# Masked cross-attention: weights times values in float32 by four 32-column tiles, and evictions of the turned weights by two engines in turn

## The chip, the cores and the metric

The kernel runs on 1 core of one Trainium2 chip. The metric is the device time of one execution in microseconds. The kernel before took 1824.59 us (median of 3 runs, 1823.38 to 1826.69). One core has five engines that run their own instruction streams and meet at semaphores: TensorE (matrix products, PE in the views, with its weight loads as PEld), VectorE (DVE), ScalarE (ACT), GpSimd (POOL) and SyncE (SP), which here only issues DMAs.

## The reference, cut to what matters

A two-layer network over x (4 batches, 128 rows, 512 columns) and a context of 2048 rows for each batch. Each layer adds cross-attention, self-attention and a feed-forward part to x. The change lies in the cross-attention of the second layer, with 16 heads of 32 columns and a mask over the 2048 keys:

```python
qh = (q @ Wq.T).reshape(B, Sq, H, d).transpose(0, 2, 1, 3)
kh = (k @ Wk.T).reshape(B, -1, H, d).transpose(0, 2, 1, 3)
vh = (v @ Wv.T).reshape(B, -1, H, d).transpose(0, 2, 1, 3)
scores = jnp.einsum('bhqd,bhkd->bhqk', qh, kh)
scores = jnp.where(mask[:, None, :, :], jnp.float32(-1000000000.0), scores) * scale
attn = jax.nn.softmax(scores, axis=-1)
out = jnp.einsum('bhqk,bhkd->bhqd', attn, vh)
out = out.transpose(0, 2, 1, 3).reshape(B, Sq, Hd)
return out @ Wo.T
```

All is float32. The kernel makes large products either in plain float32, where one matmul leaves two records of weight load and product in the trace, or from operands that are split into a rounded high part and the rest (type float32r), where one product becomes several single-record matmuls.

## The kernel before, in words

The order of all work is written out by hand: every engine has one function per stage, and the engines wait for each other's counts on semaphores. The masked cross-attention (`cross_pe`, `cross_act`, `cross_dve`, `cross_pool`, `cross_sp`) walks through 256 steps g: 4 batches by 8 pairs of heads by 8 pieces of 256 keys. Twelve steps ahead of g the scores of a head and 512 keys are made; VectorE adds the mask to them and takes the maximum (line 1417), ScalarE takes exponentials into TT eight steps ahead (line 1365). In step g itself:

- turn(g): TensorE transposes four 128x128 blocks of weights (two key tiles of two heads) into one of two banks (line 1298).
- score(g + 12): one product of 512 columns (line 1288).
- value(g - 2): two steps later, the turned weights times the values.

Between them every step of the first part carries one unit of background work: the keys and values of the other three batches (`kv_pe`, through `mm3`, lines 128 to 130), which end after step 160. After eight steps a pair of heads is done: ScalarE copies the sums (line 1380), VectorE scales the outputs (line 1448), and TensorE projects the pair (line 1332), at first eight pairs at a time, later pair by pair.

The value product before works with split operands. ScalarE copies the turned bank, rounded, to PTH (line 1372), VectorE subtracts that from the bank into PTL (line 1428). GpSimd splits the values of a pair in the same way (lines 1501 and 1503) from VR, which a DMA loads, into VG, where the high and low parts of each head's 32 columns lie side by side: 128 columns of weights. Two matmuls for each key tile (lines 1321 and 1322) put four blocks of 32 rows into the bank, one for each head and part of the values, for the columns of both heads; VectorE picks each head's own (two instructions), and the projection's weights, which have each head's rows twice, add the two parts. The softmax sums are spread over rows by two matmuls with 0/1 rows LR that a DMA loads (line 1315).

SP issues, in the order of the steps, the loads of keys (three buffers), of queries, masks and values, and the stores and loads of the background work. Its load of a pair's values waits until GpSimd has split the ones before.

Of the kernel before, what the change touches and what calls it, by code (L numbers as in the profile page):

```python
# [94 lines left out]
def build(nc, I, out, D):  # L95
    ctx = ExitStack()
    with ctx:
# [905 lines left out]
        ld_lr, st_q = S.keep("ld", 16), S.keep("st", 48)  # L1003
# [113 lines left out]
        VG = A("VG", [128, 2, 16, 128], F32R)  # L1117
        at_t = A.at
        VR = A("VR", [128, 1024])
# [5 lines left out]
        PTH = A("PTH", [128, NP, 512], F32R)  # L1125
        PTL = A("PTL", [128, NP, 512], F32R)
# [6 lines left out]
        LR = YT[:, 2, 0:256].rearrange("p (a q) -> p a q", a=2)  # L1133
# [120 lines left out]
        s_exp, p_high, o_kept = S.new("act", 256), S.new("act", 256), S.new("act", 32)  # L1254
        cross_root = S.new("act", 3)
        s_masked, s_max, p_low = S.new("dve", 256), S.new("dve", 64), S.new("dve", 256)
        sums_diag, o_scaled, x_added, cross_var = S.new("dve", 32), S.new("dve", 32), S.new("dve", 4), S.new("dve", 3)
        vg_high, vg_low, mask_made = S.new("pool", 32), S.new("pool", 32), S.new("pool", 4)
        ld_qs, ld_vr, ld_mask = [S.keep("ld", 16) for _ in range(2)], S.keep("ld", 16), S.keep("ld", 16)
# [9 lines left out]
        assert R.at <= B1.at  # L1269

        def cross_pe(bg, bg2):
# [18 lines left out]
            def turn(g):  # L1290
# [9 lines left out]
                emptied[bk] = p_low[g]  # L1300

            def value(g):
                p, pc, q = g // 8, g % 8, g % NP
                vb = value_bank[p]
                pe.wait_ge(*p_low[g])
                if pc == 0:
                    pe.wait_ge(*vg_low[p])
# [4 lines left out]
                    if p == 0:  # L1312
                        pe.wait_ge(*ld_lr[0])
# [43 lines left out]
        def cross_act(bg, bg2):  # L1357
# [46 lines left out]
        def cross_dve(bg, bg2):  # L1404
# [36 lines left out]
            def value(g):  # L1441
                p, pc = g // 8, g % 8
                if pc == 7:
                    vb, hp = value_bank[p], p % 8
# [42 lines left out]
        def cross_pool():  # L1487
# [6 lines left out]
            def load_vg(g):  # L1494
                if g < 32:
                    hi, lo = (VG[:, g % 2].rearrange("p k (h x d) -> p (k h) x d", h=2, x=2)[:, :, x] for x in range(2))
                    src = VR[:].rearrange("p (k d) -> p k d", d=32)
                    pool.wait_ge(*ld_vr[g])
                    if g >= 2:
                        pool.wait_ge(*v_mm[8 * (g - 2) + 7])  # L1500
# [1475 lines left out]
def layouts(inputs):  # L2976
# [4 lines left out]
    ar = {}  # L2981
# [75 lines left out]
```

## Time and profile before

| | |
|---|---|
| median of 3 runs | 1824.59 us (1823.38 to 1826.69) |
| profiled execution | 1827.8 us |
| its span, first to last instruction | 1826.4 us |
| TensorE busy | 1742.8 us, 95% |
| VectorE busy | 1172.3 us, 64% |
| ScalarE busy | 984.8 us, 54% |
| GpSimd busy | 236.8 us, 13% |
| masked cross-attention's steps | 680.8 to 1278 us |
| granted clock of TensorE, mean | 0.983 |

The views that follow are of this one execution. A line of the page stands for a group of equal instructions. In a timeline the numbers ahead are the start and the duration; matmuls are pipelined, and their ends are modelled, so that durations of neighbours overlap: the distance between two starts tells how long the engine was held. Where a row stands for several instructions (x4), its duration goes from the first start to the last end. The busy share of an engine is an average over stages with different limits.

### The profile page before, as it was taken

To read this page: it belongs to the slowest core of one execution; us is meant where nothing else is said; L and a number is where in the kernel's file an instruction comes from. 1 tells how busy PE (TensorE), PEld (TensorE's weight loads), DVE (VectorE), ACT (ScalarE), POOL (GpSimd) and SP (SyncE) were. 2 spreads that over 40 slices of the span, in tenths; PEclk is the share of its full clock that TensorE was granted. 3 is DMA by queue.
4 is the path that set the end of the run, shared out by engine and by line. 5 is a ranking of instruction groups with operands and counts; after the bars stand their busy time and mean duration, and the time that the engine had idled before them with its cause. 6 is when DMAs were issued, how large, how long until landed. Compare 5 with 4: busy or idle time off the path is not lost.

```text
span 1826.4 us, 26578 instructions
## 1 busy us (share of the span) xinstructions
PE 1742.8 (95%) x9474; PEld 1429.8 (78%) x9474; DVE 1172.3 (64%) x2457; ACT 984.8 (54%) x2037; POOL 236.8 (13%) x138
## 2 busy tenths in 40 slices
PE   8999999999999999999999999999899879999998
PEld 5778888877888789999899888887455557778787
DVE  5777777765544246667677767998534356775755
ACT  6676666652443135565566656887322345665653
POOL 0000000000000031112111312232101012221222
PEclk9999999999999999999999999999999879999999
DMA  6322322217501698778677767677500347786721
GB/s 229 120 104 81 104 81 94 81 59 293 173 1 65 210 306 252 238 233 239 191 238 232 237 198 206 183 196 234 200 6 7 127 150 258 244 308 199 274 69 62
DMA packets 146848, 309.53 MB, mean 169 GB/s; under 512 B 11440, under 2 KB 100784, under 8 KB 135152
## 3 DMA queue, kind: packets, MB, share of 16 engines
q1 hardware_dynamic: 144784, 301.32, 50.9%
q0 software_dynamic: 1920, 6.36, 1.1%
q8 instruction: 82, 1.34, 0.3%
q14 instruction: 62, 0.51, 0.1%
HBM read 226.88 MB, written 80.76 MB: 168 GB/s over the span
## 4 chain that ended last, share of the span: by engine, by line
PE 78%; DVE 10%; ACT 4%; issue 3%; DMA 2%; DVEq 1%; SPq 1%; POOL 0%; ACTq 0%; POOLq 0%
PE bank L128 13%; PE bank L130 13%; PE bank L129 13%; PE bank L1298 4%; PE bank L2219 4%; PE bank L2220 4%; PE bank L2223 4%; PE bank L1694 4%; PE bank L1321 2%; PE bank L1322 2%; PE bank L1288 2%; DVE PTL L1428 2%; DVE TT L1417 2%; PE bank L1787 2%; ACT T L1837 1%
## 5 line engine op out<-in xcount | busy, mean ns | idle before, releaser
L1372 ACT CAST PTH<-bank 128x512 fp32r<-128x512 f32 x256 | 149.9, 586 | 166.2 <-PE bank L1298 166.2
L1428 DVE TENSOR_TENSOR PTL<-bank,PTH 128x512 fp32r<-128x512 f32 x256 | 176.0, 687 | 94.6 <-ACT PTH L1372 93.6
L2520 DVE TENSOR_TENSOR WS<-EW,WS 128x1024 fp32r<-128x1024 f32 (+1 forms) x120 | 148.3, 1243 | 83.0 <-ACT WS L2358 80.8
L1365 ACT ACTIVATE TT<-TT,MX 128x512 f32<-128x512 f32 x256 | 186.5, 729 | 8.5 <-DVE MX L1423 8.5
L1417 DVE CUSTOM_DVE_ANT_0 TT<-bank,MASK 128x512 f32<-128x512 f32 x256 | 174.2, 682 | 2.1 <-PE bank L1288 1.9
L2358 ACT CAST WS<-EW 128x1024 fp32r<-128x1024 f32 (+1 forms) x144 | 139.2, 978 | 64.5 <-PE bank L2223 63.7
L1298 PE MATMUL bank<-IDN,TT 128*128 128x128 f32 x1024 | 155.2, 274 | 4.1 <-DVE PTL L1428 3.7
L128 PE MATMUL bank<-BCH,WKT 128*128 128x256 f32 x512 | 148.2, 289 | 4.5 <-DVE BCL L355 4.5
L129 PE MATMUL bank<-BCL,WKT 128*128 128x256 f32 x512 | 144.8, 283 | 0.0
L130 PE MATMUL bank<-BCH,WKT 128*128 128x256 f32 x512 | 144.8, 283 | 0.0
L1321 PE MATMUL bank<-PTH,VG 128*128 128x256 f32 x512 | 142.6, 300 | 0.2 <-DVE PTL L1428 0.2
L1298 PEld LDWEIGHTS bank<-IDN,TT 128*128 128x128 f32 x1024 | 118.8, 140 | 21.2 <-issue 5.6
L1322 PE MATMUL bank<-PTL,VG 128*128 128x256 f32 x512 | 133.3, 282 | 0.0
L2219 PE MATMUL bank<-WS,XG 128*128 128x512 f32 (+1 forms) x288 | 111.3, 386 | 1.9 <-DVE XG L2525 1.4
L1492 POOL TENSOR_SCALAR MASK<-YT 128x2048 bf16<-128x2048 uint8 x4 | 22.1, 5523 | 673.3 <-DMA YT<-in_mask 673.3
L2220 PE MATMUL bank<-WS,XG 128*128 128x512 f32 (+1 forms) x288 | 108.2, 376 | 0.0
L1322 PEld LDWEIGHTS bank<-PTL,VG 128*128 128x128 f32 x512 | 97.3, 190 | 11.9 <-issue 3.4
L128 PE MATMUL bank<-WVT,BCH 128*128 128x512 f32 x256 | 103.1, 403 | 3.5 <-DVE EKL L364 3.5
L128 PE MATMUL bank<-WKH,CTH 128*128 128x512 f32 x256 | 103.4, 404 | 2.3 <-ACT bank L529 1.1
L128 PEld LDWEIGHTS bank<-BCH,WKT 128*128 128x128 f32 x512 | 97.9, 191 | 6.8 <-DVE BCL L355 5.1
L129 PE MATMUL bank<-WVT,BCH 128*128 128x512 f32 x256 | 101.6, 397 | 0.0
L128 PE MATMUL bank<-FH,CNH 128*128 128x512 f32 x256 | 99.8, 390 | 1.8 <-DVE CNL L662 1.7
(320 smaller groups left out, 4365.3 us busy)
## 6 DMA issues: line engine op xcount, KB each, us to landing
EW<-in_ewg SPq DMA_DIRECT2D x48, 1024.0 KB, 5.6
KST<-tmp_k SPq DMA_DIRECT2D x43, 768.0 KB, 5.8
tmp_k<-EKH SPq DMA_DIRECT2D x128, 256.0 KB, 2.8
EW<-in_ewg SPq DMA_DIRECT2D x24, 768.0 KB, 4.6
CT<-in_ctxT SPq DMA_DIRECT2D x32, 512.0 KB, 3.2
CN<-in_ctxN SPq DMA_DIRECT2D x32, 512.0 KB, 3.2
BCT<-in_ctxT SPq DMA_DIRECT2D x32, 512.0 KB, 3.6
tmp_k<-EKL SPq DMA_DIRECT2D x64, 256.0 KB, 2.8
```

Source lines behind the costliest of these rows:

```text
L128: pe.matmul(o, ah, bh, start=start, stop=False, skip_group_check=skip)
L129: pe.matmul(o, ah, bl, start=False, stop=False, skip_group_check=skip)
L130: return pe.matmul(o, al, bh, start=False, stop=stop, skip_group_check=skip)
L1298: m = pe.transpose(bank[bk][:, 128 * j:128 * j + 128], TT[:, n % 4, 128 * kt:128 * kt + 128], IDN[:])
L1321: pe.matmul(bank[vb][:, 0:256], v, PTH[:, q, js], start=(kt == 0), stop=False)
L1322: m = pe.matmul(bank[vb][:, 0:256], v, PTL[:, q, js], start=False, stop=(kt == 15))
L1365: act.activation(TT[:, n % 4, cs], TT[:, n % 4, cs], ACT.Exp, bias=MX[:, n % 4, 5:6], scale=SC1, accum_out=SUM[:, b % 2, h, kc:kc + 1]).th ...
L1372: act.copy(PTH[:, g % NP], bank[turn_bank[g]][:]).then_inc(*p_high.up)
L1417: dve.tensor_tensor_reduce(TT[:, sl, 512 * kc:512 * kc + 512], bank[(0, 1, 4)[g % 3]][:], MASK[:, b % 2, 512 * kc:512 * kc + 512], 1.0, NE ...
L1428: dve.tensor_tensor(PTL[:, q], bank[turn_bank[g]][:], f(PTH[:, q]), ALU.subtract).then_inc(*p_low.up)
L2219: pe.matmul(o, a[j][0], WS[:, s, 0, j * w:j * w + w], start=start and j == 0, stop=False)
L2220: pe.matmul(o, a[j][1], WS[:, s, 0, j * w:j * w + w], start=False, stop=False)
```

## The change

The values stay float32 as they are loaded, 64 columns for a pair of heads and a key tile; GpSimd's split, VR and LR go. The turned weights are copied once, unrounded, into PT: by ScalarE in even steps, by VectorE in odd ones. The value product of a step is four float32 matmuls of 128 columns, one for each of two heads and two key tiles, each with 32 columns of weights and with its own 32 rows of the bank as output. The bank so holds, for each head, the sums over even and over odd key tiles, which the projection adds. VectorE scales a pair's outputs by one instruction in place of two. The sums go by two matmuls with 64 columns of ones each.

```diff
-        VG = A("VG", [128, 2, 16, 128], F32R)
+        VG = A("VG", [128, 2, 16, 64])
-        VR = A("VR", [128, 1024])
-        PTH = A("PTH", [128, NP, 512], F32R)
-        PTL = A("PTL", [128, NP, 512], F32R)
+        PT = A("PT", [128, NP, 512])
...
-            sp.dma_start(LR, I["lr"]).then_inc(*ld_lr.up)
...
+        def p_kept(g):
+
+            return (p_dve if g % 2 else p_act)[g // 2]
...
             def value(g):
-                pe.wait_ge(*p_low[g])
+                pe.wait_ge(*p_kept(g))
                 if pc == 0:
-                    pe.wait_ge(*vg_low[p])
+                    pe.wait_ge(*ld_vg[p % 2][p // 2])
...
                     for h in range(2):
-                        m = pe.matmul(bank[vb][:, 256:384], LR[:, h, :], DG[:, h, :], start=(h == 0), stop=(h == 1))
+                        m = pe.matmul(bank[vb][64 * h:64 * h + 64, 256:384], ONES[:, 0:64], DG[:, h, :], start=True,
+                                      stop=True)
...
                 for j in range(2):
                     kt = 2 * pc + j
-                    v = VG[:, p % 2, kt, :]
-                    js = slice(256 * j, 256 * j + 256)
-                    pe.matmul(bank[vb][:, 0:256], v, PTH[:, q, js], start=(kt == 0), stop=False)
-                    m = pe.matmul(bank[vb][:, 0:256], v, PTL[:, q, js], start=False, stop=(kt == 15))
+                    for h in range(2):
+                        at, row = 256 * j + 128 * h, 64 * h + 32 * j
+                        m = pe.matmul(bank[vb][row:row + 32, 0:128], VG[:, p % 2, kt, 32 * h:32 * h + 32],
+                                      PT[:, q, at:at + 128], start=(pc == 0), stop=(pc == 7))
                 m.then_inc(*v_mm.up)
...
             def turn(g):
-                act.wait_ge(*t_mm[g])
-                if g >= NP:
-                    act.wait_ge(*v_mm[g - NP])
-                act.copy(PTH[:, g % NP], bank[turn_bank[g]][:]).then_inc(*p_high.up)
+                if g % 2 == 0:
+                    act.wait_ge(*t_mm[g])
+                    if g >= NP:
+                        act.wait_ge(*v_mm[g - NP])
+                    act.copy(PT[:, g % NP], bank[turn_bank[g]][:]).then_inc(*p_act.up)
...
             def turn(g):
-                q = g % NP
-                dve.wait_ge(*p_high[g])
-                dve.tensor_tensor(PTL[:, q], bank[turn_bank[g]][:], f(PTH[:, q]), ALU.subtract).then_inc(*p_low.up)
+                if g % 2:
+                    dve.wait_ge(*t_mm[g])
+                    if g >= NP:
+                        dve.wait_ge(*v_mm[g - NP])
+                    dve.tensor_copy(PT[:, g % NP], bank[turn_bank[g]][:]).then_inc(*p_dve.up)
...
-                    for h in range(2):
-                        r = slice(64 * h, 64 * h + 64)
-                        m = dve.tensor_tensor(OTS[r, hp, :], bank[vb][r, 128 * h:128 * h + 128], OTS[r, hp, :], ALU.mult)
-                        if h == 0:
-                            own.count(m)
-                    m.then_inc(*o_scaled.up)
+                    dve.tensor_tensor(OTS[:, p % 8, :], bank[value_bank[p]][:, 0:128], OTS[:, p % 8, :],
+                                      ALU.mult).then_inc(*o_scaled.up)
...
-                    if g:
-                        sp.wait_ge(*vg_low[g - 1])
+                    if g >= 2:
+                        sp.wait_ge(*v_mm[8 * (g - 2) + 7])
                     if h == 0:
                         sp.wait_ge(*vw[8 * b + 7])
-                    sp.dma_start(VR[:], VD[b, h // 2]).then_inc(*ld_vr.up)
+                    sp.dma_start(VG[:, g % 2], VD[b, h // 2].rearrange("p (k d) -> p k d", d=64)
+                                 ).then_inc(*ld_vg[g % 2].up)
```

What stands in the rows of TensorE in one step that carries background work, first before (transposes, score, four value matmuls of 256 columns, the first background matmul), then now, where a line number is one higher from the turn on:

```order
L1298 MATMUL bank<-IDN,TT 128x128 x4
L1288 MATMUL bank<-KSB,QS 128x512
L1321 MATMUL bank<-PTH,VG 128x256
L1322 MATMUL bank<-PTL,VG 128x256
L1321 MATMUL bank<-PTH,VG 128x256
L1322 MATMUL bank<-PTL,VG 128x256
L128 MATMUL bank<-WVT,BCH 128x512
```

```order
L1299 MATMUL bank<-IDN,TT 128x128 x4
L1289 MATMUL bank<-KST,QS 128x512
L1321 MATMUL bank<-PT,VG 32x128 x4
L128 MATMUL bank<-WVT,BCH 128x512
L129 MATMUL bank<-WVT,BCH 128x512
```

The four value matmuls with 128 output rows have become four with 32 output rows and half the columns; the work on both sides of them is the same.

VectorE's rows in the steps around a pair's scaling, after the background work is over, before and then now (the ISA rows are the mask and maximum of line 1417, 1418 now, and its result):

```order
L1428 TENSOR_TENSOR PTL<-bank,PTH 128x512
L1417 ISA TT,MX<-bank,MASK 128x512
L1417 ISA MX 128x1
L1448 TENSOR_TENSOR YT<-bank,YT 64x128 x2
L1428 TENSOR_TENSOR PTL<-bank,PTH 128x512
L1417 ISA TT,MX<-bank,MASK 128x512
L1417 ISA MX 128x1
L1428 TENSOR_TENSOR PTL<-bank,PTH 128x512
L1417 ISA TT,MX<-bank,MASK 128x512
```

```order
L1431 COPY PT<-bank 128x512
L1418 ISA TT,MX<-bank,MASK 128x512
L1418 ISA MX 128x1
L1448 TENSOR_TENSOR YT<-bank,YT 128x128
L1418 ISA TT,MX<-bank,MASK 128x512
L1418 ISA MX 128x1
L1431 COPY PT<-bank 128x512
L1418 ISA TT,MX<-bank,MASK 128x512
L1418 ISA MX 128x1
L1423 TENSOR_REDUCE MX<-MX 128x1
```

The subtraction of every step has become a copy in every second one, and the scaling one instruction.

SP's rows around a load of values late in the background work, before and then now, with the semaphores that each waits for (s_pool is GpSimd's, s_pe TensorE's, s_dve, s_act and s_st those of VectorE, ScalarE and the stores; KST and KSA are buffers of keys):

```order
L1553 DMA KST<-tmp_k 96x2048 [waits s_pe27]
L405 DMA tmp_v<-EV 128x8x128 [waits s_dve71,s_act70]
L1538 DMA VR<-tmp_v 128x1024 [waits s_pool86]
L1553 DMA KST<-tmp_k 96x2048 [waits s_pe27]
L1553 DMA KSA<-tmp_k 96x1024 [waits s_pe27]
```

```order
L1534 DMA KST<-tmp_k 96x2048 [waits s_pe27]
L405 DMA tmp_v<-EV 128x8x128 [waits s_dve71,s_act70]
L1518 DMA VG<-tmp_v 128x1024 [waits s_pe18]
L1534 DMA KST<-tmp_k 96x2048 [waits s_pe27]
L1534 DMA KSA<-tmp_k 96x1024 [waits s_pe27]
```

The load stands at the same place and waits for TensorE's value product, and not for GpSimd's split.

## Rows read from the trace of the kernel before

**Rows 1.** The page's part 1: busy us, share of the span, instructions.
```profile
PE 1742.8 (95%) x9474; PEld 1429.8 (78%) x9474; DVE 1172.3 (64%) x2457; ACT 984.8 (54%) x2037; POOL 236.8 (13%) x138
```

**Rows 2.** Two stretches, line 1298 alone: stretch, length, PE and PEld busy (count), clock, DMA.
```profile
680.80:1132.10 451.30, 95.79 (x640) 76.71 (x641) 1.00 0.75 227
1132.10:1278.00 145.90, 59.36 (x384) 42.00 (x383) 1.00 0.70 207
```

**Rows 3.** The same stretches, all engines: PE, PEld, DVE, ACT, POOL busy, clock, DMA.
```profile
680.80:1132.10 451.30, 451.30 (x3106) 410.20 (x3105) 307.17 (x744) 260.76 (x586) 80.33 (x43) 1.00 0.75 227
1132.10:1278.00 145.90, 138.60 (x939) 116.56 (x937) 134.22 (x372) 115.36 (x284) 37.77 (x22) 1.00 0.70 207
```

**Rows 4.** The second of these stretches, line 130 alone, the background products.
```profile
1132.10:1278.00 145.90, 0.20 (x1) 0.00 (x0) 1.00 0.70 207
```

**Rows 5.** All engines in 64 steps of the second stretch.
```profile
1145.18:1241.83 96.65, 91.97 (x627) 77.84 (x625) 93.39 (x266) 80.06 (x201) 27.47 (x16) 1.00 0.73 202
```

**Rows 6.** Waits in these 64 steps: who waited for whom, us, times, longest.
```profile
PE bank L1298 <- DVE PTL L1428: 2.6, 9, 0.3
```

**Rows 7.** Timeline of PE in one step of the first stretch: start, us, what.
```profile
910.65 0.60 PE L1298 MATMUL bank<-IDN,TT 128*128 128x128 f32 x4
911.00 0.48 PE L1288 MATMUL bank<-KST,QS 96*128 96x512 f32 x1
911.32 0.28 PE L1321 MATMUL bank<-PTH,VG 128*128 128x256 f32 x1
911.43 0.28 PE L1322 MATMUL bank<-PTL,VG 128*128 128x256 f32 x1
...
911.67 0.28 PE L1322 MATMUL bank<-PTL,VG 128*128 128x256 f32 x1
911.79 0.40 PE L128 MATMUL bank<-WVT,BCH 128*128 128x512 f32 x1
...
913.18 0.38 PE L1298 MATMUL bank<-IDN,TT 128*128 128x128 f32 x2
```

**Rows 8.** Timeline of PE: the sums' two matmuls of a pair.
```profile
902.04 0.61 PE L1315 MATMUL bank<-YT 128*128 128x128 f32 x4
```

**Rows 9.** Timeline of PE: float32 products of 128 columns on the whole array.
```profile
139.68 1.50 PE L482 MATMUL bank<-WV,KV 128*128 128x128 f32 x12
```

**Rows 10.** Line 1755, the 64-row products of self-attention: ns min/median/max, first and last start.
```profile
L1755 PE MATMUL bank<-KT,QT x128: 272/272/419, 1308.9 to 1438.0; 64*128 64x128 f32 x128
```

**Rows 11.** Timeline of PE where line 1755's products begin, and where they end.
```profile
1391.54 0.60 PE L169 MATMUL bank<-IDN,YN 128*128 128x128 f32 x4
1392.07 0.71 PE L1755 MATMUL bank<-KT,QT 64*128 64x128 f32 x8
...
1393.51 0.61 PE L1755 MATMUL bank<-KT,QT 64*128 64x128 f32 x8
1394.06 1.55 PE L1694 MATMUL bank<-WA,YT 128*128 128x512 f32 x3
```

**Rows 12.** Timeline of PEld behind that end, in the same stretch.
```profile
1394.59 0.19 PEld L1694 LDWEIGHTS bank<-WA,YT 128*128 128x128 f32 x1 [0.24 <-issue]
1395.02 0.19 PEld L1694 LDWEIGHTS bank<-WA,YT 128*128 128x128 f32 x1 [0.24 <-issue]
```

**Rows 13.** Groups in the 64 steps of rows 5: busy us, mean ns, idle before.
```profile
L1428 DVE TENSOR_TENSOR PTL<-bank,PTH 128x512 fp32r<-128x512 f32 x64 | 43.9, 686 | 1.3 <-ACT PTH L1372 0.6
...
L1372 ACT CAST PTH<-bank 128x512 fp32r<-128x512 f32 x65 | 37.6, 578 | 9.8 <-PE bank L1298 9.8
...
L1448 DVE TENSOR_TENSOR YT<-bank,YT 64x128 f32<-64x128 f32 x16 | 4.6, 286 | 0.3
```

**Rows 14.** The chain of waits in the stage: start, us, what.
```profile
872.92 6.91 PE bank L1332 x16
```

**Rows 15.** The values' load and split in the second stretch: ns min/median/max; landing.
```profile
L1503 POOL TENSOR_TENSOR VG<-VR,VG x8: 2388/2392/2398, 1153.7 to 1237.6; 128x1024 fp32r<-128x1024 f32 x8
...
DMA to landing us min/median/max: 5.5/6.8/7.7
```

More of the change, by code:

```diff
@@ L1002, in build @@
         xq_low = S.new("dve", 4)
-        ld_lr, st_q = S.keep("ld", 16), S.keep("st", 48)
+        st_q = S.keep("st", 48)
         def ffn_pe(bg):
@@ L1132, in build @@
         OTS = YT[:, 0:2, :].rearrange("p a (c q) -> p (a c) q", c=4)
-        LR = YT[:, 2, 0:256].rearrange("p (a q) -> p a q", a=2)
         DG = YT[:, 2, 256:512].rearrange("p (a q) -> p a q", a=2)
@@ L1253, in build @@
         sums_mm, wo_mm = S.new("pe", 32), S.new("pe", 32)
-        s_exp, p_high, o_kept = S.new("act", 256), S.new("act", 256), S.new("act", 32)
+        s_exp, p_act, o_kept = S.new("act", 256), S.new("act", 128), S.new("act", 32)
         cross_root = S.new("act", 3)
-        s_masked, s_max, p_low = S.new("dve", 256), S.new("dve", 64), S.new("dve", 256)
+        s_masked, s_max, p_dve = S.new("dve", 256), S.new("dve", 64), S.new("dve", 128)
         sums_diag, o_scaled, x_added, cross_var = S.new("dve", 32), S.new("dve", 32), S.new("dve", 4), S.new("dve", 3)
-        vg_high, vg_low, mask_made = S.new("pool", 32), S.new("pool", 32), S.new("pool", 4)
-        ld_qs, ld_vr, ld_mask = [S.keep("ld", 16) for _ in range(2)], S.keep("ld", 16), S.keep("ld", 16)
+        mask_made = S.new("pool", 4)
+        ld_qs, ld_vg = ([S.keep("ld", 16) for _ in range(2)] for _ in range(2))
+        ld_mask = S.keep("ld", 16)
         ld_keys = [[S.keep("ld", 16)], [S.keep("ld", 16)], [S.keep("ld", 16), S.keep("ld", 16)]]
@@ L1299, in turn @@
                 m.then_inc(*t_mm.up)
-                emptied[bk] = p_low[g]
+                emptied[bk] = p_kept(g)
             def value(g):
@@ L1311, in value @@
                     pe.wait_ge(*sums_diag[p])
-                    if p == 0:
-                        pe.wait_ge(*ld_lr[0])
                     for h in range(2):
-                        m = pe.matmul(bank[vb][:, 256:384], LR[:, h, :], DG[:, h, :], start=(h == 0), stop=(h == 1))
+                        m = pe.matmul(bank[vb][64 * h:64 * h + 64, 256:384], ONES[:, 0:64], DG[:, h, :], start=True,
+                                      stop=True)
                     m.then_inc(*sums_mm.up)
@@ L1443, in value @@
                 if pc == 7:
-                    vb, hp = value_bank[p], p % 8
                     dve.wait_ge(*o_kept[p])
-                    for h in range(2):
-                        r = slice(64 * h, 64 * h + 64)
-                        m = dve.tensor_tensor(OTS[r, hp, :], bank[vb][r, 128 * h:128 * h + 128], OTS[r, hp, :], ALU.mult)
-                        if h == 0:
-                            own.count(m)
-                    m.then_inc(*o_scaled.up)
+                    dve.tensor_tensor(OTS[:, p % 8, :], bank[value_bank[p]][:, 0:128], OTS[:, p % 8, :],
+                                      ALU.mult).then_inc(*o_scaled.up)
             def project(step):
@@ L1492, in load_mask @@
                 pool.tensor_scalar(MASK[:, b % 2], MU, MASKED, None, ALU.mult).then_inc(*mask_made.up)
[L1494 to L1500, printed above, removed]
-                    pool.tensor_copy(hi, src).then_inc(*vg_high.up)
-                    pool.wait_ge(*vg_high[g])
-                    pool.tensor_tensor(lo, src, f(hi), ALU.subtract).then_inc(*vg_low.up)
-            pool.wait_ge(*xq_mm[3])
-            load_mask(0)
-            load_mask(1)
-            load_vg(0)
-            load_vg(1)
-            for g in range(256 + 2):
-                if g < 256 and (g + 12) % 64 == 63 and (g + 12) // 64 < 2:
-                    load_mask((g + 12) // 64 + 2)
-                if g >= 2 and (g - 2) % 8 == 7:
-                    load_vg((g - 2) // 8 + 2)
+            pool.wait_ge(*xq_mm[3])
+            for b in range(4):
+                load_mask(b)
         def cross_sp(bg, bg2):
@@ L3007, in layouts @@
     ar["L1o"] = kp(np.broadcast_to(wo, (8, 2, 2, 32, 512)).reshape(1024, 512))
-    lr = np.zeros((128, 2, 128), np.float32)
-    lr[:, 0, :64] = lr[:, 1, 64:] = 1
-    ar["lr"] = lr
     ar["w1"], ar["w2"] = kp(a["L0_ffn_w1"]), kp(a["L0_ffn_w2"])
```

## The prediction

> **What bounds the kernel now.** I read the busy shares of the page first, then engine by engine the stretch that the edit touches, then single steps. Over the whole run TensorE is busy for 95% of the span [rows 1]; which engine decides in the masked cross-attention has to be read there. That stage makes 256 steps (one turn, one score, one value product each). The transposes of line 1298, four to a step, count them: 640 in the first 451.30 us and 384 in the next 145.90 us, so 160 steps and 96 steps [rows 2]. In the first stretch TensorE is busy for all 451.30 us, VectorE for 307.17 and ScalarE for 260.76 [rows 3]: TensorE is the bound, because each step also carries a unit of the background keys and values (lines 128 to 130). Those are over at 1132 us; one such row is left behind that point [rows 4]. In the second stretch a step takes 145.90 / 96 = 1.52 us. Of 96.65 us there, VectorE is busy for 93.39, TensorE for 91.97, ScalarE for 80.06 [rows 5], and it is TensorE's turns that wait for VectorE's subtractions [rows 6]: VectorE decides, with TensorE close behind.
>
> One step of the first stretch in order of start times [rows 7]: four transposes and the score from 910.65 to 911.32 (0.67 us), the four value matmuls from 911.32 to 911.79 (0.47, or 0.12 each), the background unit from 911.79 to 913.18 (1.39). The durations overlap, so I add distances between starts, not durations.
>
> **The change part by part.** *Value product.* Out: four matmuls of 256 columns, 0.47 us. In: four float32 matmuls of 128 columns, each for 32 columns of weights. A float32 matmul leaves two records: the two matmuls of line 1315 leave four [rows 8]. So eight records. On the whole array twelve such records of line 482 take 1.50 us, and one of this length lasts 0.27, so one follows another after (1.50 - 0.27) / 11 = 0.112 us [rows 9, 10]. One after the other the eight would cost 0.90. How far do four narrow tiles overlap? No row of before has a tile narrower than 128 columns. The nearest one splits the array by rows: the 64-row products of line 1755 run two at a time, eight records starting within 0.61 - 0.27 = 0.34 us, which is four pairs 0.113 apart [rows 10, 11]. If four column tiles do what two row tiles do, the eight records fill two slots: 0.22 us. Bounds: 0.22 and 0.90; I take 0.22, by that row.
>
> *Going in and out of the split.* Line 1755 also shows what it costs to change the array's shape. In: the last whole-array transpose starts at 1391.54 + 0.33 = 1391.87 and the first split one at 1392.07, 0.20 us later where 0.11 is usual, and the first eight take 0.71 where a later eight take 0.61: 0.09 + 0.10. Out: the last split one starts at 1393.51 + 0.34 = 1393.85, the next whole one at 1394.06 (0.21, not 0.11), and that one holds the array until 1394.59, 0.53 where the next takes 0.43 [rows 10 to 12]: 0.10 + 0.10. Together 0.39 us for one visit. Of the 0.10 behind the entry I read the weight load that nothing covers; with 32 columns in place of 128 it may be 0.025, which saves 0.08; four starts one behind the other may add 0.02. Before, the value product had no such visit; now each of the 256 steps has one, for transposes, score and background are whole-array work on both sides. So the new value product costs 0.22 + 0.39 less 0.08 to plus 0.02: 0.54 to 0.63, and I take 0.58.
>
> The Trainium skill, TensorEngine Tiling (Array Packing), section Tiling Modes, says that changing the tiling mode, not just the tile, drains TensorE. By that rule the visit costs something in every step, and the trace agrees for row tiles with 0.39 us; without it the sum would be that of the first rival below.
>
> First stretch: 0.58 - 0.47 = +0.11 us for each of 160 steps = +18 us (+11 to +26). Nothing covers it, TensorE being full.
>
> *Sums.* Once per eight steps, four whole-array records (4 x 0.112 = 0.45 us, [rows 8]) become four in two 64-column tiles: two slots, 0.22, and one more change of shape of about half a visit, 0.2. I count no difference; with no change of shape 32 times 0.2 = 6 us less, which lies inside the range.
>
> *Evictions.* ScalarE made 256 rounded copies (0.578 us), VectorE 256 subtractions (0.686) [rows 13]; now each engine makes 128 plain copies of the same 128x512, which I price at these two. In the 64 steps of [rows 5] VectorE's 93.39 us lose 32 x 0.686 and, of the halved scaling of line 1448, 8 x 0.286: 69.1, or 1.08 us a step. ScalarE's 80.06 lose 32 x 0.578: 61.6, or 0.96. In the first stretch this is hidden under a full TensorE and worth nothing. In the second the bound passes from VectorE to TensorE: transposes and score 0.67, value 0.58, sums 0.45 / 8 = 0.06, projection 2 records of 6.91 / 16 = 0.43 us per eight steps, 0.11 [rows 7, 8, 14]: 1.42 us. So 1.52 - 1.42 = 0.10 us less for 96 steps = -10 us (-13 at 0.54, -5 at 0.63). VectorE's copy now waits for the turn and for the value product four steps back; behind it in its queue stand the score of twelve steps ahead and a background subtraction, both with slack at 1.08 us of work in 1.42. A turn needs the bank of two steps before, 2.8 us, against one copy and two exponentials.
>
> *GpSimd and the loads.* GpSimd's split of the values (2.39 us of subtraction and a copy for each of 32 pairs [rows 15]) goes; GpSimd is busy for 13% of the span [rows 1], and its part fits several times into the eight steps of a pair, so I count nothing. The load of a pair's values now waits, in SP's queue, for the last value product of the pair two before, in place of GpSimd. Behind it stand key loads and background stores that wait for TensorE's work of the same step anyway. It lands 5.5 to 7.7 us after issue [rows 15] and is wanted nine steps later, at least 12.8 us: covered. Should it not be, 32 x 1 us would be the order of it. The load of the 0/1 rows and its wait happen once: nothing.
>
> Sum: +18 - 10 = +8 us on the profiled execution's 1827.8 (span 1826.4 and 1.4 around it), so 1835.8. That execution is 3.2 us above the median of the three runs, 1824.59; on that scale **1833 us**. This case's own range is -2 to +21: 1823 to 1846.
>
> A second place of the skill, TensorE: Matmul & The Clock Gate, Part 3 (Packing small matmuls), gives 2.38 times for three column tiles, so as an estimate 3.2 times for four. By it the eight records would take 0.28, the value product 0.64, and the sum would be +27 - 4, 1848; no run here shows it.
>
> **The rivals.** *Column tiles switch for free, four at once.* For: the 0.39 was read on row tiles only. Against: it is the same to 0.01 us in both directions of a visit. Value 0.22: -0.25 x 160 = -40; then 0.84 + 0.22 = 1.06 on TensorE, so VectorE's 1.08 decides, -0.44 x 96 = -42 at best; I say -75: 1750 us. *They switch for free, but two at once*, as the row tiles ran: 4 x 0.112 = 0.45; -3, and 1.29 a step in the second stretch, -22: 1800 us. *On the other side: they pay for the change and only two run at once*, because four separate moving streams have to be read from the same partitions, which the two row tiles (64 partitions each) never asked for. Value 0.45 + 0.35 = 0.80: +0.33 x 160 = +53, and 0.84 + 0.80 = 1.64 against 1.52, +12: 1890 us. It decides from the point where the four records of a slot take over 0.112 us. *No overlap at all*, with the change paid: 1.25: +125 + 55: 2005 us. Nothing in the rows excludes it; the row tiles speak against it.
>
> **How the numbers follow.** Chances: the forecast 0.56, free and four 0.12, free and two 0.10, paid and two 0.15, no overlap 0.07. About 0.2% (3.7 us) is what a measurement can tell from no change. Faster takes both free cases and 0.05 of the forecast's lower end: 0.27. Same takes another 0.11 of the forecast. Slower takes its remaining 0.40 and both paid rivals: 0.62. The range 1797 to 1897 holds the forecast (0.56), free and two (0.10) and most of paid and two (0.13), and leaves out 1750 and 2005.
>
> **What would show it.** In the changed profile the distance from the score's start to the next background matmul should grow by 0.11 us; the first narrow load should start about 0.2 us behind the last whole-array matmul's start, and so should the first whole-array one behind it; the four tiles' first records should start within some 0.02 us of each other. The first stretch should take about 469 us and the second about 136, with VectorE near 1.1 us busy a step. A second stretch under 125 us, or narrow loads that start before the score is through, would make the forecast wrong on the fast side; eight records 0.112 us apart, or pairs, on the slow side. A granted clock under 1.00 in these stretches [rows 3] would be a price that I have not counted.

## The result and the profile after

The changed kernel takes 1817.64 us (median of four runs, 1817.28 to 1818.28), the kernel before 1825.64 in the same comparison (four runs). The measured ratio is 0.9948, with an interval from 0.9935 to 0.9960 (the two medians alone give 0.9956): faster by half a per cent, where slower by 8 us was forecast, at 1833. The time lies inside the wide range (1797 to 1897) and 5 us under the likeliest case's own (1823 to 1846).

The line of the profile page that answers to [rows 1]: TensorE is busy for as long as before; VectorE, ScalarE and GpSimd are busy for less.

```profile
PE 1741.0 (96%) x10498; PEld 1333.4 (73%) x10498; DVE 1086.8 (60%) x2297; ACT 918.9 (51%) x1909; POOL 126.2 (7%) x74
```

The same two stretches as in [rows 2, 3]. The first two rows are the transposes alone (line 1299 now) and say by their counts that the steps are 160 and 96 again; those of the second fence, the last of them 64 steps of the second stretch as in [rows 5], are all engines: PE, PEld, DVE, ACT, POOL busy, clock, DMA.

```profile
680.70:1140.70 460.00, 97.00 (x640) 75.71 (x641) 1.00 0.75 223
1140.70:1270.00 129.30, 62.91 (x384) 40.17 (x384) 1.00 0.81 234
```

```profile
680.70:1140.70 460.00, 460.00 (x3738) 353.62 (x3737) 253.59 (x647) 217.71 (x506) 10.73 (x2) 1.00 0.75 223
1140.70:1270.00 129.30, 128.38 (x1333) 75.88 (x1331) 103.71 (x310) 93.48 (x238) 0.00 (x0) 1.00 0.81 234
1153.40:1238.70 85.30, 85.30 (x882) 51.02 (x880) 74.00 (x225) 65.78 (x170) 0.00 (x0) 1.00 0.81 221
```

The first stretch is 8.7 us longer (forecast +18), the second 16.6 shorter (forecast -10). In the 64 steps TensorE is busy all the time and VectorE for 74.00 / 64 = 1.16 us of 1.33 a step. The bound has passed from VectorE to TensorE, as the waits of these steps show too: ScalarE's copies wait for TensorE's turns and VectorE's masking waits for its scores, where in [rows 6] TensorE waited for VectorE.

```profile
ACT PT L1373 <- PE bank L1299: 19.4, 31, 1.6
DVE TT L1418 <- PE bank L1289: 7.1, 15, 0.7
PEld bank L1321 <- issue: 13.2, 56, 0.2
PEld bank L1299 <- issue: 12.5, 63, 0.2
```

The last two rows are the change of the array's shape: about once a step the narrow load (line 1321), and about once a step the transposes' load, stand for 0.2 us with nothing to wait for.

Where in the second stretch the time went is read from the starts of the transposes. The eight steps of a pair took 1.18, 1.61, 1.85, 2.57, 1.15, 1.16, 1.20 and 1.30 us before (medians over the stretch), and 1.18, 1.18, 1.55, 2.03, 1.17, 1.18, 1.18 and 1.18 now. A plain step is no shorter. Nearly all of the gain stands in the steps around the sums (the third) and the projection (the fourth), where in the 64 steps before TensorE's projection (line 1332) waited for VectorE's scaling:

```profile
PEld bank L1332 <- DVE YT L1448: 3.9, 7, 0.6
```

One step of the first stretch on TensorE, the answer to [rows 7]; then its weight loads; then a plain step of the second stretch.

```profile
910.02 0.48 PE L1289 MATMUL bank<-KST,QS 96*128 96x512 f32 x1
910.43 0.43 PE L1321 MATMUL bank<-PT,VG 128*32 128x128 f32 x8
910.78 0.50 PE L128 MATMUL bank<-WVT,BCH 128*128 128x512 f32 x1
911.12 0.39 PE L129 MATMUL bank<-WVT,BCH 128*128 128x512 f32 x1
911.35 0.39 PE L130 MATMUL bank<-WVT,BCL 128*128 128x512 f32 x1
...
912.27 0.60 PE L1299 MATMUL bank<-IDN,TT 128*128 128x128 f32 x4
912.63 0.47 PE L1289 MATMUL bank<-KST,QS 96*128 96x512 f32 x1
913.03 0.42 PE L1321 MATMUL bank<-PT,VG 128*32 128x128 f32 x8
```

```profile
910.42 0.16 PEld L1321 LDWEIGHTS bank<-PT,VG 128*32 128x32 f32 x8 [0.25 <-issue]
910.78 0.19 PEld L128 LDWEIGHTS bank<-WVT,BCH 128*128 128x128 f32 x1 [0.20 <-issue]
910.89 0.19 PEld L129 LDWEIGHTS bank<-WVT,BCH 128*128 128x128 f32 x1
```

```profile
1202.54 0.66 PE L1299 MATMUL bank<-IDN,TT 128*128 128x128 f32 x4
1202.95 0.48 PE L1289 MATMUL bank<-KST,QS 96*128 96x512 f32 x1
1203.36 0.43 PE L1321 MATMUL bank<-PT,VG 128*32 128x128 f32 x8
1203.72 0.66 PE L1299 MATMUL bank<-IDN,TT 128*128 128x128 f32 x4
```

The eight narrow records begin 0.41 us behind the score, where the value product began 0.32 behind it in [rows 7]: 0.09 for going in. From them to the next whole-array load are 0.35. That load begins together with its product and not ahead of it, and the first background product holds the array for 911.12 - 910.78 = 0.34, where its likes take 0.23: 0.11. That it is this load which takes the 0.11 is my reading; no run parts it from the change itself. Before a transpose the same shows as a group of 0.66 instead of 0.60. In single records the four tiles start at 910.426, .433, .440 and .446, their second passes 0.133 later, and the next whole-array load 0.20 behind the last of these. A plain step of the first stretch (median) went from 2.54 to 2.61, one with sums from 3.03 to 2.92; a plain step of the second takes 1203.72 - 1202.54 = 1.18.

The evictions, answering to [rows 13]: a plain copy by VectorE lasts as long as the subtraction did, one by ScalarE as long as the rounded copy did.

```profile
L1431 DVE COPY PT<-bank 128x512 f32<-128x512 f32 x32 | 22.1, 690 | 2.4
```

```profile
L1373 ACT COPY PT<-bank 128x512 f32<-128x512 f32 x32 | 18.8, 586 | 19.4 <-PE bank L1299 19.4
```

### The profile page after: what moved, and what is told of

Its sections match the earlier page's. It is cut to its first block, busy times and chain, and to the rows that moved or that the text cites. A ratio compares the mean times of both kernels' runs of the same rounds, so it can differ in the third digit from the quotient of the medians.

```text
span 1817.0 us, 28242 instructions
## 1 busy us (share of the span) xinstructions
PE 1741.0 (96%) x10498; PEld 1333.4 (73%) x10498; DVE 1086.8 (60%) x2297; ACT 918.9 (51%) x1909; POOL 126.2 (7%) x74
## 4 chain that ended last, share of the span: by engine, by line
PE 85%; DVE 5%; ACT 3%; DMA 2%; issue 2%; DVEq 1%; SPq 1%; POOL 0%; ACTq 0%; POOLq 0%
PE bank L128 15%; PE bank L130 13%; PE bank L129 13%; PE bank L1299 7%; PE bank L1321 5%; PE bank L2200 4%; PE bank L2201 4%; PE bank L2204 4%; PE bank L1675 4%; PE bank L1289 3%; PE bank L1768 2%; PE bank L1332 1%; ACT T L1818 1%; PE bank L1686 1%; PE bank L1755 1%
## 5 line engine op out<-in xcount | busy, mean ns | idle before, releaser
L1299 PE MATMUL bank<-IDN,TT 128*128 128x128 f32 x1024 | 159.9, 279 | 0.0
L128 PE MATMUL bank<-BCH,WKT 128*128 128x256 f32 x512 | 154.5, 302 | 4.1 <-DVE BCL L355 4.1
L1431 DVE COPY PT<-bank 128x512 f32<-128x512 f32 x128 | 88.3, 690 | 102.2 <-PE bank L1299 99.3
L130 PE MATMUL bank<-BCH,WKT 128*128 128x256 f32 x512 | 145.4, 284 | 0.0
L1373 ACT COPY PT<-bank 128x512 f32<-128x512 f32 x128 | 75.3, 588 | 113.1 <-PE bank L1299 113.0
L330 ACT CAST EKH<-bank 128x512 fp32r<-128x512 f32 x64 | 37.5, 586 | 180.1 <-PE bank L130 170.0
L128 PE MATMUL bank<-WVT,BCH 128*128 128x512 f32 x256 | 110.8, 433 | 3.4 <-DVE EKL L364 3.4
L1321 PE MATMUL bank<-PT,VG 128*32 128x128 f32 x2048 | 108.8, 285 | 0.2 <-DVE PT L1431 0.2
L364 DVE TENSOR_TENSOR EKL<-bank,EKH 128x512 fp32r<-128x512 f32 x64 | 44.2, 691 | 101.7 <-ACT EKH L330 101.7
L130 PE MATMUL bank<-WVT,BCL 128*128 128x512 f32 x256 | 100.9, 394 | 0.0
L129 PE MATMUL bank<-WVT,BCH 128*128 128x512 f32 x256 | 100.5, 393 | 0.0
```

Of the source, the lines that this page charges most:

```text
L128: pe.matmul(o, ah, bh, start=start, stop=False, skip_group_check=skip)
L129: pe.matmul(o, ah, bl, start=False, stop=False, skip_group_check=skip)
L130: return pe.matmul(o, al, bh, start=False, stop=stop, skip_group_check=skip)
L1299: m = pe.transpose(bank[bk][:, 128 * j:128 * j + 128], TT[:, n % 4, 128 * kt:128 * kt + 128], IDN[:])
L1321: m = pe.matmul(bank[vb][row:row + 32, 0:128], VG[:, p % 2, kt, 32 * h:32 * h + 32], PT[:, q, at:at + 128], start=(pc == 0), stop=(pc == 7))
L1431: dve.tensor_copy(PT[:, g % NP], bank[turn_bank[g]][:]).then_inc(*p_dve.up)
```

## The experiments

All edits are to the changed kernel, and are shown in short form. For every kernel the table gives, from the starts of its records, the first stretch (first transpose to the last background product), the second (from there to the last transpose) and all that comes behind, in us. Expected times stand on the scale of the changed kernel's 1817.6; the measured ratio is to the kernel before in the same comparison, and the last column is that ratio times 1825.64. For the changed kernel itself that gives 1816.1, so the last column is to be compared with 1816.1. Where an expectation counts 2048 matmuls, it means the trace's records, two to each float32 matmul.

| kernel | first | second | behind | median | ratio | on one scale |
|---|---|---|---|---|---|---|
| before | 451.1 | 143.8 | 550.7 | 1825.64 | 1 | 1825.6 |
| changed | 459.9 | 127.2 | 549.2 | 1817.64 | 0.9948 | 1816.1 |
| one tile for all four | 535.7 | 172.2 | 529.1 | 1917.41 | 1.0482 | 1913.6 |
| one matmul of four | 457.9 | 125.8 | 527.9 | 1793.36 | 0.9805 | 1790.0 |
| VectorE copies all | 459.9 | 134.7 | 549.6 | 1822.46 | 0.9965 | 1819.3 |
| ScalarE copies all | 459.9 | 127.7 | 549.8 | 1815.06 | 0.9918 | 1810.7 |
| two steps a visit | 434.8 | 121.4 | 549.7 | 1786.03 | 0.9766 | 1782.9 |
| four steps a visit | 420.6 | 117.8 | 547.2 | 1767.63 | 0.9670 | 1765.4 |
| sums in 32 columns | 456.7 | 125.4 | 545.6 | 1810.95 | 0.9913 | 1809.8 |
| value product last | 452.6 | 127.7 | 547.8 | 1811.24 | 0.9909 | 1809.0 |
| two visits a step | 526.8 | 131.8 | 549.5 | 1888.06 | 1.0335 | 1886.8 |
| four steps, sums in 32 | 417.8 | 119.2 | 546.6 | 1764.51 | 0.9662 | 1763.9 |
| eight steps, sums in 32 | 409.5 | 118.1 | 547.5 | 1754.42 | 0.9604 | 1753.3 |

The theory: four tiles run side by side, and each visit to them (narrow matmuls in a row, between whole-array ones) costs a fixed price for going in and coming out; that price and the visits' number decide the first stretch, and TensorE the second. The rivals: the price lies in the matmuls, or an evicting engine decides.

**Do the four tiles overlap?** First, for six of the eight steps of each pair, all four matmuls go to one tile:

```
-  at, row = 256 * j + 128 * h, 64 * h + 32 * j
+  at, row = 256 * j + 128 * h, (64 * h + 32 * j) * (pc in (0, 7))
```

> In six of a pair's eight steps (192 of 256) all four value matmuls go through the same 32-column tile, one onto the other; the sums of three tiles are left out there. Theory (the four tiles run at once, a value product is two slots of 0.11 us and a change of the array's shape of about 0.3 us): eight slots in place of two, 6 x 0.112 x 192 = +129 us on the changed kernel's 1817.6, about 1947. Rival (the tiles were running one behind the other anyway and the change of shape is nearly free): no change, 1815 to 1820.

Second, in the same steps only one of the four matmuls is left:

```
   for h in range(2):
+      if 0 < pc < 7 and (j or h):
+          continue
```

> In six of a pair's eight steps only one of the four value matmuls is made; the other three are left out there. Theory (four at once; the visit to the narrow shape is what costs): the skew of three more starts, 0.02 us, in 192 steps, -4 to 0 us, so 1814 to 1818. Rival (the four share the array in time): three quarters of the product goes, 0.1 to 0.67 us in 192 steps, 1690 to 1798.

TensorE with all four in one tile (second stretch), and with only one matmul (first stretch):

```profile
1291.36 1.06 PE L1321 MATMUL bank<-PT,VG 128*32 128x128 f32 x8
1292.35 0.66 PE L1299 MATMUL bank<-IDN,TT 128*128 128x128 f32 x4
```

```profile
907.05 0.41 PE L1323 MATMUL bank<-PT,VG 128*32 128x128 f32 x2
907.39 0.38 PE L128 MATMUL bank<-BCH,WKT 128*128 128x256 f32 x1
```

From narrow start to the next whole-array start, eight records in one tile take 0.99 us, eight over four tiles 0.36, and two in one tile 0.34. Six more records in one tile cost 0.65, 0.109 each; three more tiles cost 0.02. So the four run wholly side by side. The two stretches together are 120.8 us longer with one tile (expected 129) and 3.4 shorter with one matmul (expected up to 4), both by the theory. The total times are not: both lie more than 20 us under their expectation, and 20 of these are not in the stage. Line 2200 of the changed kernel, and its twin (line 2202) in the run with one matmul:

```profile
L2200 PE MATMUL bank<-WS,XG 128*128 128x512 f32 (+1 forms) x288 | 111.4, 387 | 1.8 <-DVE XG L2506 1.4 <-DVE XG L2511 0.4
```

```profile
L2202 PE MATMUL bank<-WS,XG 128*128 128x512 f32 (+1 forms) x264 | 102.4, 388 | 2.3 <-DVE XG L2508 1.4 <-DVE XG L2513 0.9
```

The experts that follow run a second block only for those with more than 128 tokens. Both kernels leave out or mix up sums, so the attention output is another, and with it the routing: in both traces three experts run a second block where four did, 24 of this group's 288 products go, and everything behind the stage is 20 us shorter. An edit that changes values must be read by its stretch where later work depends on the data.

**Which engine decides the second stretch?** All turned weights are copied by one engine, with every turn's wait on that engine alone:

```
 def p_kept(g):
-    return (p_dve if g % 2 else p_act)[g // 2]
+    return p_dve[g]        # and p_act[g] in the other run
```

> VectorE makes all 256 copies of the turned weights, so that it has as much to do as before the change, and ScalarE none. Theory (the second stretch gained because VectorE lost half of its passes over the bank): VectorE gets 74.00 / 64 + 0.69 / 2 = 1.50 us a step against 1.33, +0.17 x 96 = +16 us, 1834, and a first stretch within 2 us of 460. Rival (the gain came from ScalarE's half or from GpSimd's split going): within 4 us of 1817.6.

> ScalarE makes all 256 copies and VectorE none. Theory (TensorE sets 1.33 us a step; VectorE's subtraction was all that had to go): ScalarE gets 65.78 / 64 + 0.59 / 2 = 1.32 us a step, just what TensorE needs: 0 to +6 us, 1818 to 1824. Rival (both engines have to share the copies for the gain): the second stretch goes back to 1.50 us a step, +16 us, 1834.

The second stretch with VectorE's copies, then with ScalarE's:

```profile
1140.20:1274.80 134.60, 130.15 (x1308) 75.40 (x1306) 127.38 (x355) 66.50 (x188) 0.00 (x0) 1.00 0.75 224
```

```profile
1141.00:1268.60 127.60, 127.22 (x1308) 75.30 (x1305) 75.56 (x260) 113.28 (x283) 0.00 (x0) 1.00 0.81 235
```

VectorE at 127.38 of 134.60 decides again, but only 7.5 us are lost, less than half of what was expected. In the 64 steps VectorE is busy for 89.41 of 91.07 us, 1.40 a step and not 1.50: the 32 copies more add 89.41 - 73.99 = 15.4 us, 0.48 each, where I had counted the 0.69 that a record lasts. VectorE's records overlap: in these steps the mask's record begins 0.60 us behind a copy's start. The total can't tell this run from its rival (0.9965 and 0.9948, with intervals that overlap); the stretch does. It also says that VectorE's passes over the turned weights are not the whole gain: with all of them back, the stretch is still 9.1 us under the kernel before. In the 64 steps VectorE's busy time fell from 93.39 to 89.41 us, of which the halved scaling is some 2.3; what else made the 9.1 is open, and no run puts GpSimd's split back.

In the other run ScalarE at 113.28 of 127.60 does not decide, and the stretch is the changed kernel's to 0.5 us. The first stretch is 459.9 in all three: there the evictions are worth nothing, as forecast. That the run with ScalarE's copies has a lower ratio is not to be seen in either stretch; where it comes from is open.

**What does a visit cost?** The value products of two, and of four steps, stand one behind the other (the second with eight buffers, `NP = 8`):

```
-  value(g - 2)
+  if g % 2 == 1:                      # g % 4 == 1
+      for v in range(g - 3, g - 1):   # g - 5
+          value(v)
```

> The value products of two steps are issued one behind the other, every second step: 128 visits to the narrow tiles where the changed kernel has 256, with the same 2048 matmuls. Theory (a visit costs a fixed 0.27 to 0.32 us for going into the narrow shape and out again, beside about 0.13 us for each pass over the four tiles; TensorE bounds both stretches): 80 visits fewer in the first stretch by 0.32 us is -26 us, 48 fewer in the second by 0.29 us is -14 us, so about 1778 us where the changed kernel has 1818. Rival 1 (the cost goes with the number of matmuls, 0.54 us for eight, and not with the visit): the count is the same, 1818 within 3 us. Rival 2 (a visit's fixed cost is what the row-tiled pairs of self-attention showed, about 0.11 us): 128 by 0.11 is -14 us, 1804.

> As the run with two steps, but the value products of four steps in one visit (64 visits) and eight buffers of turned weights in place of four. Theory: a plain step loses 3/4 of 0.32 us, 0.24 by 160 steps is -38 us in the first stretch; in the second TensorE would come to 1.33 - 0.22 = 1.11 us per step, below VectorE's busy 1.16, so VectorE bounds it at 1.16 to 1.25 and the stretch loses 8 to 16 us: 1764 to 1772 us. Rival 1 (cost per matmul): 1818 within 3 us. Rival 2 (0.11 us per visit): 192 by 0.11 is -21, 1797.

In the first stretch 80 visits fewer give 25.1 us and 120 fewer give 39.3: 0.31 and 0.33 a visit. TensorE in the run with two steps a visit shows where it goes: 16 records take 910.21 - 909.64 = 0.57 us to the next product, against 0.35 for eight. A second block costs 0.22; what is left of a visit is fixed.

```profile
909.23 0.48 PE L1289 MATMUL bank<-KSA,QS 96*128 96x512 f32 x1
909.64 0.64 PE L1321 MATMUL bank<-PT,VG 128*32 128x128 f32 x16
910.21 0.39 PE L128 MATMUL bank<-BCH,WKT 128*128 128x256 f32 x1
910.43 0.28 PE L129 MATMUL bank<-BCL,WKT 128*128 128x256 f32 x1
```

Both rivals (nothing, and 0.11 a visit) fall. In the second stretch two steps give 5.8 us where 14 were expected, and four 9.4 where 8 to 16 were: VectorE's 100 us come near the 118 to 121 that are left, and single transposes wait for its copies, here with four steps a visit from 1145 to 1215 us:

```profile
PEld bank L1299 <- DVE PT L1433: 6.2, 13, 0.5
```

Then each step goes to the tiles twice:

```
+  if g >= 2: value(g - 2, 0)     # first key tile, ahead of the turn
   turn(g); score(g + 12)
-  value(g - 2)
+  value(g - 2, 1)                # second key tile
```

> Each step goes to the narrow tiles twice: the value matmuls of its first key tile stand ahead of the transposes, those of its second where all stood. 512 visits where the changed kernel has 256, the same 2048 matmuls. Theory (the runs with 128 and 64 visits gave 0.31 us for each visit saved in the first stretch, and a visit that ends before a transpose is some 0.05 us cheaper, by the run that moves the value product behind the background work): +0.26 by 160 steps is +42 us, +0.26 to 0.31 by 96 steps is +25 to +30 us, so 1885 to 1890 us where the changed kernel has 1818. Rival (the price lies in the eight matmuls standing in one block, or in the wait for the turned weights, and smaller blocks overlap with their neighbours): 1818 to 1840.

The total is as expected, but its parts are not: the first stretch is 66.9 us longer (42 expected) and the second 4.6 (25 to 30). TensorE around one added visit, and then in the second stretch:

```profile
944.75 0.40 PE L130 MATMUL bank<-WVT,BCL 128*128 128x512 f32 x1
945.08 0.41 PE L1321 MATMUL bank<-PT,VG 128*32 128x128 f32 x4
945.42 0.66 PE L1299 MATMUL bank<-IDN,TT 128*128 128x128 f32 x4
...
1303.35 0.48 PE L1289 MATMUL bank<-KST,QS 96*128 96x512 f32 x1
1303.76 0.43 PE L1321 MATMUL bank<-PT,VG 128*32 128x128 f32 x8
```

Four records over two tiles take 0.34 us, nearly what eight over four take: splitting a visit repeats all of it, its two passes too. The trace has 297 visits in the first stretch where the changed kernel's has 158, so an added one costs 66.9 / 139 = 0.48 and not the fixed part alone; a plain step is 0.49 longer (3.10 against 2.61). In the second stretch no background work stands between one step's second half and the next one's first. They meet and make one visit of eight records, so no visit was added there; I had overlooked that. Of the 4.6 us, 12 x 0.33 = 4.0 stand in the steps with sums (1.88 against 1.55), where the sums' own shape stands between the two halves. The first stretch agrees with a price for each visit, of another size than expected; that the total agrees is chance.

**Sums and exit.** The sums' broadcast goes by four 32-column tiles, like the products; and, in a run by itself, the value product goes behind the background unit, so that a visit ends before a transpose:

```
-  for h in range(2):
-      m = pe.matmul(bank[vb][64*h:64*h+64, 256:384], ONES[:, 0:64], DG[:, h, :], start=True, stop=True)
+  for j in range(2):
+      for h in range(2):
+          row = 64 * h + 32 * j
+          m = pe.matmul(bank[vb][row:row+32, 256:384], ONES[:, 0:32], DG[:, h, :], start=True, stop=True)
```

> Only the row sums' broadcast is changed: four 32-column tiles instead of two 64-column tiles, so that sums and value products have one shape. Theory (the two 64-column matmuls bring a change of shape of their own, since a step with sums is 0.31 us longer than one without, where a pass over four narrow tiles takes about 0.13): -0.17 us by 32 pairs, about -5 us, 1812 to 1814. Rival (the 0.31 us are the matmuls themselves and the wait for the diagonal, the shape has no part in it): 1818, or up to +4 us since there are 64 matmuls more.

```
-  value(g - 2); bg2(1)
+  bg2(1); value(g - 2)
```

> The value product is issued behind the step's unit of background work, so that in the first stretch the visit to the narrow tiles ends before a float32 transpose (as it does in the second) and not before the background's first 128-column matmul; it also starts behind the background's last matmul and not behind the transposes or scores. Theory (leaving the tiles costs 0.106 us before the background's matmul and 0.055 before a transpose, because what is left uncovered is the next load): -0.05 us by some 150 steps, about -7 us, 1810. Rival 1 (the price of leaving does not depend on what follows): 1818 within 3 us. Rival 2 (the eviction of the turned weights and the scores are now late for VectorE and ScalarE in the first stretch): slower, 1825 or more.

In the second stretch a plain step takes 1.18 us, one with sums 1.40 with 32 columns and 1.55 with 64. So the sums cost 0.22 in the products' shape and 0.37 in their own: that shape costs 0.15 a pair, 5 us in the two stretches (3.2 and 1.8). The total is 6.3 us lower on the one scale, where about 5 were expected; in this trace another 3.6 are gone behind the stage, which the edit doesn't touch. The changed kernel shows that second change of shape, sums first and products 0.37 us behind them:

```profile
1199.37 0.48 PE L1289 MATMUL bank<-KSB,QS 96*128 96x512 f32 x1
1199.78 0.44 PE L1314 MATMUL bank<-YT,ONES 128*64 128x128 f32 x4
1200.15 0.43 PE L1321 MATMUL bank<-PT,VG 128*32 128x128 f32 x8
1200.51 0.66 PE L1299 MATMUL bank<-IDN,TT 128*128 128x128 f32 x4
```

The product behind the background unit shortens the first stretch by 7.3 us (7 expected) and leaves the second alone: a plain step takes 2.56 against 2.61. The visit now begins behind a background product, 0.21 us behind its start where 0.12 is usual, so going in is 0.09 as it was behind the score; leaving is 0.05 cheaper before a transpose, as the theory has it.

```profile
907.35 0.28 PE L130 MATMUL bank<-BCH,WKT 128*128 128x256 f32 x1
907.56 0.42 PE L1321 MATMUL bank<-PT,VG 128*32 128x128 f32 x8
907.92 0.66 PE L1299 MATMUL bank<-IDN,TT 128*128 128x128 f32 x4
```

**Put together.** Sums in 32 columns with four steps, and with eight steps a visit (`NP = 12`):

> Four steps' value products in one visit, eight buffers of turned weights, and the row sums' broadcast by 32-column tiles like the products. Theory: the two gains add, since the one is in the number of visits and the other in the sums' own change of shape: about 51 us under the changed kernel for the first and 5 for the second, 1760 to 1763 us. Rival (with a visit that begins with the sums, the sums' own shape falls into the same visit and 32-column tiles save nothing, or VectorE bounds the second stretch and hides it there): 1766 to 1768.

> All eight steps of a pair of heads in one visit (32 visits), twelve buffers of turned weights, sums by 32-column tiles. Theory: 32 visits fewer than with four steps to a visit; 20 of them in the first stretch by 0.31 us are -6 us; in the second VectorE is busy for 1.05 us of 1.22 a step, so of 12 by 0.3 us perhaps half comes through, -2: 1752 to 1755 us. Rival (the value products now come in one block of some 2 us, and the turned weights' buffers or the background's evictions wait for it): 1760 or slower.

The sums' gain beside four steps is 2.8 us in the first stretch and none in the second; in the ratios (0.9670 to 0.9662) it can't be told from nothing, so the total doesn't part its two cases. The records do for the first stretch: a visit with sums holds TensorE for 1.23 us in place of 1.38, so the sums' own shape was paid inside a visit of four steps too. Eight steps take the first stretch to 409.5, 50 us under the changed kernel's, and come out where the theory put them. TensorE in a visit of a whole pair, and the second stretch's middle:

```profile
1121.76 0.43 PE L1316 MATMUL bank<-YT,ONES 128*32 128x128 f32 x8
1122.00 1.93 PE L1323 MATMUL bank<-PT,VG 128*32 128x128 f32 x64
1123.86 0.66 PE L1299 MATMUL bank<-IDN,TT 128*128 128x128 f32 x4
```

```profile
1100.00:1190.00 90.00, 83.86 (x1038) 63.85 (x1036) 83.91 (x265) 77.38 (x200) 0.00 (x0) 1.00 0.90 242
```

64 records take 1.86 us, 0.23 a step's block, and the step is limited by VectorE and TensorE alike (93% each). This version beats both kernels: 1754.42 us, ratio 0.9604 (0.9581 to 0.9627).

## Why the prediction was wrong

The forecast's mechanism is what happened: four tiles at once, a price for the shape both ways in every step, evictions free in the first stretch, the bound of the second passing from VectorE to TensorE. Nothing in the rows shows a cost of the loads (a value load now lands 3.9 us after its issue); that GpSimd's split was worth nothing has no run of its own. The forecast's sign was the difference of two opposed terms, +18 and -10, and each came out 7 to 9 us lower. The sizes in them failed:

- **The step that failed: "Going in and out of the split".** I took 0.36 us for a visit (0.58 less two slots of 0.22). The runs give 0.31 to 0.33 before a background product, and 0.05 less before a transpose. The two slots were right, 0.22 to 0.23. Of the row tiles' 0.39 [rows 10 to 12], narrow loads do save the whole 0.08 (two narrow records take 0.34 to the next whole-array start, of which 0.133 and 0.200 are the second pass and the wait to the load). I had added 0.02 for four starts one behind the other, and chosen the middle of 0.54 to 0.63; the steps show 0.47 + 0.07 = 0.54, the lower end. That is 0.04 by 160, 6 us of the first stretch.
- **One price for two exits.** My rows of an exit end before 512-column products. In the second stretch the visit ends before a transpose, where the group takes 0.66 instead of 0.60. The plain step is 1.18 there, where 0.67 + 0.58 = 1.25 was forecast: 0.07, of which 0.04 is the visit's size from above and the rest the cheaper exit. By 96 steps that is the second stretch's 7 us.
- **Sums.** I counted no difference, 0.45 us before and 0.42 now. They take 0.37: the two slots' 0.22 was right, the change of shape is 0.15 and not 0.2. In the first stretch the step with sums has its visit behind the background unit, so it ends before a transpose, which is 0.05 cheaper. Against a plain step's +0.07, the step with sums and the one behind it together come out 0.12 us a pair lower, by 20 pairs 2.4 us of the first stretch.
- **The rest of the second stretch held.** 1.18, sums 0.37 / 8 and projection 0.85 / 8 make 1.33, as measured. VectorE came to 1.16 where 1.08 was forecast, not the bound in either case: I had taken off 0.686 us for each pass that goes, but 24.2 us less of records were only 93.39 - 74.00 = 19.4 less of busy time, because VectorE's records overlap.

Of the signs named beforehand, the four starts lie within 0.02 us, and the first whole-array load starts 0.20 us behind the last narrow matmul's start. On the way in the 0.20 is there behind a transpose (0.202, in the last steps, which have no scores); behind the score's 512 columns it is 0.41, 0.09 more than the value product's 0.32 before. The distance from the score to the first background product did not grow, it went from 0.79 to 0.76: the sign was named wrongly, for the end of a visit's price falls behind that product's start. To the second background product it grew from 1.02 to 1.10, 0.08 in place of 0.11. The first stretch took 460 and not 469, the second 129 and not 136; the granted clock is 1.00 in both, as before. By the lower end of my own bounds the sum was -2, and the two traces differ by -9.3 (8.8, -16.6, and -1.5 behind the stage). The cheaper exit (3 us), the sums (2.4) and the 1.5 us behind the stage, which no term explains, make the rest. Both free-switching rivals fall with the 0.31 a visit, the two rivals with less overlap fall with the runs with one tile.

The Trainium skill's rule in TensorEngine Tiling (Array Packing), section Tiling Modes, that a change of mode drains TensorE, agrees with this trace: out of the tiles 0.20 us pass from the last start to the next load, where 0.11 is usual, and into them 0.09 us more than before the change.

## What to carry to other kernels

When a forecast is the difference of two terms that rest on one unknown, work the sum at that unknown's ends before giving it a sign. A change of the array's tiling is paid by the visit, not by the matmul: gather the work of several steps into one visit before counting on narrow tiles, and give all of it one shape. Price leaving the tiles by what follows: 0.05 us lay between a transpose and a background product here.

## What the runs showed of the hardware

- One 32-column tile with two records holds TensorE for 0.34 us and four tiles with eight for 0.36: the added three are free to 0.02 us.
- A further block of eight records in the same visit costs 0.22 to 0.23, the visit itself 0.31 to 0.33; 0.109 us is a record's slot inside one tile.
- The first narrow matmul starts 0.20 us behind the start of a transpose, 0.41 behind a 512-column score; on the way out the next whole-array matmul starts 0.20 us behind the last narrow one. Leaving the tiles costs 0.05 us less before a float32 transpose than before a background product.
- Sums in 64-column tiles directly ahead of products in 32-column tiles pay a change of shape of their own, 0.15 us.
- VectorE's plain copy of 128x512 from PSUM takes 690 ns, no less than the subtraction with rounding that it replaced (686 ns); ScalarE's takes 586. On a full VectorE a copy adds less than it lasts: 32 more of them added 0.48 us of busy time each.
